# Ordering the prefix of a selective scan: each call of a block's preparation placed by itself between the units

## What was changed

The loop over the units is written out on every engine, and each call stands at a place of its own. On TensorE the step logits and B, C of a block become two calls (r_of, bc_of), the transpose of B and C (turn_bc) comes after other work and not right behind them, and the sums and projections stand elsewhere among the units. On GpSimd the weight quantisation of the feed-forward layer (least_magnitude, round_weights, scale_weights) and dt times x are moved. On ScalarE the magnitudes and some exp and log calls are moved, and the last copy of weights (keep_weights(2)) follows unit 23. On VectorE keep_sides, keep_bc, keep_weights and the softplus calls are moved, and the four scalings for the first drive all follow unit 23. The side tile of u is 128 columns wide for each tile and not 96. No call is left out; the split of the units' quarters between VectorE and GpSimd is the same.

```diff
-BEHIND = 2
-SIDE = slice(3 * QP, 6 * QP)
+SIDE = slice(2 * QP, 6 * QP)
...
-PROJECT = {1: (1, 0), 3: (1, 1), 7: (2, 0), 9: (2, 1), 14: (3, 0), 16: (3, 1)}
-SILU = {3: (1,), 10: (2,), 17: (3,)}
-LOGITS = {4: 1, 11: 2, 18: 3}
-DT_X = {5: 1, 12: 2, 19: 3}
-AT_TURN_W = (21,)
-AT_TURN_U = 20
-AT_FIRST_DRIVE = 21
...
-AT_QUANT = (2, 7, 10, 13)
-AT_ABS = 1
...
-            def r_and_bc(c):
+            def r_of(c):
 
                 pe.wait_ge(xc_ready, (c + 1) * NH)
-                if c == SEG - 1 and (SEG - 1, SEG) in SILU.values():
-                    pe.wait_ge(fir[1], NTAP * (SEG + 1))
                 if c < SEG:
                     zero_lags()
                 for half in range(NH):
                     last = r_half(c, half)
                 last.then_inc(r_done, 1)
+
+            def bc_of(c):
+
+                pe.wait_ge(xc_ready, (c + 1) * NH)
                 for half in range(NH):
                     last = bc_half(c, half)
                 last.then_inc(bc_done, 1)
...
-            for n in range(N_UNITS):
-                exponents_of(n)
-                if n == 0:
-                    pe.wait_ge(z_kept, NH)
-                    stay_warm(sum_bank, WARM_U)
-                if n >= BEHIND: sum_up(n - BEHIND)
-                if n % (2 * NH) == 0: turn_u_pair(n // (2 * NH))
-                if n in PROJECT: project(*PROJECT[n])
-                if n in LOGITS:
-                    if LOGITS[n] < SEG:
-                        add_zeros(WARM_LOGITS)
-                    else:
-                        turn_weights(0)
-                        turn_weights(1)
-                        pe.wait_ge(w_kept, 2)
-                    r_and_bc(LOGITS[n])
-                    turn_bc(LOGITS[n])
-                if n in AT_TURN_W: turn_weights(2)
-                if n == AT_TURN_U: turn_own_u()
-            sum_up(N_UNITS - 2)
+            exponents_of(0, 0)
+            exponents_of(0, 1)
+            pe.wait_ge(z_kept, NH)
+            stay_warm(sum_bank, WARM_U)
+            turn_u_pair(0)
+            exponents_of(1, 0)
+            exponents_of(1, 1)
+            project(1, 0)
+            exponents_of(2, 0)
+            exponents_of(2, 1)
+            sum_up(0)
+            exponents_of(3, 0)
+            exponents_of(3, 1)
+            project(1, 1)
+            sum_up(1)
+            exponents_of(4, 0)
+            exponents_of(4, 1)
+            turn_u_pair(1)
+            sum_up(2)
+            add_zeros(WARM_LOGITS)
+            r_of(1)
+            bc_of(1)
+            exponents_of(5, 0)
+            exponents_of(5, 1)
+            sum_up(3)
+            turn_bc(1)
+            exponents_of(6, 0)
+            exponents_of(6, 1)
+            sum_up(4)
+            exponents_of(7, 0)
+            exponents_of(7, 1)
+            project(2, 0)
+            exponents_of(8, 0)
+            exponents_of(8, 1)
+            sum_up(5)
+            sum_up(6)
+            exponents_of(9, 0)
+            exponents_of(9, 1)
+            turn_u_pair(2)
+            project(2, 1)
+            exponents_of(10, 0)
+            exponents_of(10, 1)
+            sum_up(7)
+            exponents_of(11, 0)
+            exponents_of(11, 1)
+            sum_up(8)
+            r_of(2)
+            sum_up(9)
+            bc_of(2)
+            exponents_of(12, 0)
+            exponents_of(12, 1)
+            add_zeros(WARM_LOGITS)
+            turn_u_pair(3)
+            turn_bc(2)
+            sum_up(10)
+            exponents_of(13, 0)
+            exponents_of(13, 1)
+            project(3, 0)
+            exponents_of(14, 0)
+            exponents_of(14, 1)
+            sum_up(11)
+            sum_up(12)
+            exponents_of(15, 0)
+            exponents_of(15, 1)
+            project(3, 1)
+            sum_up(13)
+            exponents_of(16, 0)
+            exponents_of(16, 1)
+            sum_up(14)
+            turn_u_pair(4)
+            exponents_of(17, 0)
+            exponents_of(17, 1)
+            sum_up(15)
+            turn_weights(0)
+            turn_weights(1)
+            exponents_of(18, 0)
+            exponents_of(18, 1)
+            sum_up(16)
+            pe.wait_ge(w_kept, 2)
+            r_of(3)
+            sum_up(17)
+            pe.wait_ge(w_kept, 2)
+            bc_of(3)
+            exponents_of(19, 0)
+            exponents_of(19, 1)
+            sum_up(18)
+            turn_bc(3)
+            exponents_of(20, 0)
+            exponents_of(20, 1)
+            turn_u_pair(5)
+            turn_own_u()
+            exponents_of(21, 0)
+            exponents_of(21, 1)
+            turn_weights(2)
+            sum_up(19)
+            exponents_of(22, 0)
+            exponents_of(22, 1)
+            sum_up(20)
+            exponents_of(23, 0)
+            exponents_of(23, 1)
+            sum_up(21)
+            sum_up(22)
             skip(0)
-            sum_up(N_UNITS - 1)
+            sum_up(23)
             turn_drive(0)
             turn_drive(1)
...
+            weights(2, 0)
+            weights(2, 1)
+            weights(3, 0)
+            weights(3, 1)
+            first_tap(1, 1)
+            magnitudes()
+            silu_table()
+            silu_x(1, 0)
+            silu_x(1, 1)
+            exp_tables()
+            weights(4, 0)
+            weights(4, 1)
+            exp_of(1, 0)
+            log_of(1, 0)
+            weights(5, 0)
+            weights(5, 1)
+            exp_of(1, 1)
+            log_of(1, 1)
+            weights(6, 0)
+            weights(6, 1)
+            weights(7, 0)
+            weights(7, 1)
+            first_tap(2, 0)
...
+            weights(17, 1)
+            silu_table()
+            silu_x(3, 0)
+            silu_x(3, 1)
+            exp_tables()
+            weights(18, 0)
+            weights(18, 1)
+            exp_of(3, 0)
+            exp_of(3, 1)
+            log_of(3, 0)
+            log_of(3, 1)
+            weights(19, 0)
+            weights(19, 1)
+            weights(20, 0)
+            weights(20, 1)
+            keep_own_u()
+            weights(21, 0)
+            weights(21, 1)
+            weights(22, 0)
+            weights(22, 1)
+            weights(23, 0)
+            weights(23, 1)
+            keep_weights(2)
 
             def seg_step(s):
...
+            clamp(1, 0)
+            clamp(1, 1)
+            keep_u_side(1)
+            keep_bc(1)
+            weigh(4, 1)
+            softplus(1, 0)
+            run_lag(1, 0)
+            softplus(1, 1)
+            run_lag(1, 1)
+            keep_sides(1)
+            weigh(5, 2)
+            weigh(6, 1)
+            weigh(7, 2)
...
+            clamp(2, 0)
+            clamp(2, 1)
+            weigh(11, 2)
+            softplus(2, 0)
+            keep_bc(2)
+            softplus(2, 1)
+            run_lag(2, 0)
+            run_lag(2, 1)
+            keep_sides(2)
+            keep_u_side(3)
+            weigh(12, 1)
+            later_taps(3, 0, (1,))
+            later_taps(3, 0, (2,))
+            later_taps(3, 0, (3,))
+            weigh(13, 2)
+            weigh(14, 1)
+            weigh(15, 2)
+            later_taps(3, 1, (1,))
+            later_taps(3, 1, (2,))
+            later_taps(3, 1, (3,))
+            keep_u_side(4)
+            weigh(16, 1)
+            weigh(17, 2)
+            keep_weights(0)
+            keep_weights(1)
+            clamp(3, 0)
+            clamp(3, 1)
+            weigh(18, 1)
+            softplus(3, 0)
+            softplus(3, 1)
+            keep_bc(3)
+            keep_b_tokens()
+            weigh(19, 2)
+            keep_u_side(5)
+            weigh(20, 1)
+            weigh(21, 2)
+            weigh(22, 1)
+            weigh(23, 2)
+            scale_first_u((0, 1))
+            scale_first_u((2, 3))
...
-            for n in range(N_UNITS):
-                if DT_X.get(n) == SEG: dt_times_x(SEG)
-                weigh(n)
-                if n == AT_QUANT[0]: least_magnitude()
-                if n == AT_QUANT[1]: round_weights(7)
-                if n == AT_QUANT[2]: round_weights(8)
-                if n == AT_QUANT[3]: scale_weights()
-                if DT_X.get(n, SEG) < SEG: dt_times_x(DT_X[n])
+            weigh(0, 1)
+            weigh(1, 2)
+            weigh(2, 1)
+            weigh(3, 2)
+            least_magnitude()
+            round_weights(7)
+            weigh(4, 1)
+            weigh(5, 2)
+            weigh(6, 1)
+            weigh(7, 2)
+            dt_times_x(1)
+            weigh(8, 1)
+            weigh(9, 2)
+            round_weights(8)
+            weigh(10, 1)
+            weigh(11, 2)
+            dt_times_x(2)
+            scale_weights()
+            weigh(12, 1)
+            weigh(13, 2)
+            weigh(14, 1)
+            weigh(15, 2)
+            weigh(16, 1)
+            weigh(17, 2)
+            weigh(18, 1)
+            dt_times_x(3)
+            weigh(19, 2)
+            weigh(20, 1)
+            weigh(21, 2)
+            weigh(22, 1)
+            weigh(23, 2)
```

(138 more changed lines are left out.)

## The program it belongs to

```python
xz = x @ W_in
x_branch, z = jnp.split(xz, 2, axis=-1)
xc = silu(causal_conv(x_branch, conv_w) + conv_b)      # 4 taps, each channel by itself
ssm = xc @ W_x                                         # B (16), C (16) and one step logit
dt = softplus(ssm[..., -1:] + dt_bias)
def step(h, inp):
    xt, dtt, Bt, Ct = inp
    h = h * jnp.exp(dtt[:, :, None] * A) + (dtt * xt)[:, :, None] * Bt[:, None, :]
    return h, einsum('bds,bs->bd', h, Ct)
y = (ys + xc * D) * silu(z) @ W_out
x = layernorm(x + y)
x = layernorm(x + fp4_ffn(x))
```

## Where the time went without the edit

| | us |
|---|---|
| median of 2 runs | 186.21 (185.95 to 186.46) |
| the profiled execution, its own time | 186.33 |
| its span on the slowest core (all cores: 182.7 to 184.3) | 184.3 |
| busy: PE, DVE, ACT, POOL | 165.7, 145.0, 133.0, 122.3 |
| 24 units x 8 exponent products (L508): busy | 35.8 |
| 24 units x 8 summing products (L523): busy | 25.4 |
| 48 exponentials of 128x1024 (L776): busy | 46.5 |
| 24 weightings on POOL (L1268): busy | 43.5 |

### Its profile

How to read it: one execution, slowest core, us unless ns; L and a number is a source line. 1 busy time by engine, 2 the same in 40 slices (tenths; PEclk the granted TensorE clock), 3 DMA queues, 4 the chain that set the end, 5 groups by cost and what they waited for, 6 DMA issues and landing times.

```text
span 184.3 us, 2685 instructions; the slowest of 8 cores (182.7 to 184.3 us)
## 1 busy us (share of the span) xinstructions
PE 165.7 (90%) x910; PEld 73.7 (40%) x910; DVE 145.0 (79%) x223; ACT 133.0 (72%) x208; POOL 122.3 (66%) x112
## 2 busy tenths in 40 slices
PE   7999989979999799779689999999999996989991
PEld 2432333322332332132224316655666541734670
DVE  0397998399988399947496759999999995989953
ACT  2139796996769987559896899999999980244340
POOL 3204899439995717995229764998899995573263
PEclk9999999999999999999999999999999999999999
DMA  4580000000000000000007000356358570000001
GB/s 92 191 215 27 0 0 4 0 0 2 4 2 0 0 4 0 2 0 4 0 18 136 24 4 0 52 101 92 101 86 104 102 101 8 0 0 4 0 0 57
DMA packets 4844, 7.07 MB, mean 38 GB/s; under 512 B 672, under 2 KB 2272, under 8 KB 4832
## 3 DMA queue, kind: packets, MB, share of 16 engines
q1 hardware_dynamic: 4544, 6.67, 18.9%
q10 hardware_dynamic: 288, 0.25, 0.4%
HBM read 6.62 MB, written 0.29 MB: 37 GB/s over the span
## 4 chain that ended last, share of the span: by engine, by line
PE 35%; DVE 7%; ACT 6%; POOL 6%; issue 4%; DMA 3%; POOLq 0%; ACTq 0%
PE kd_banks L580 11%; PE row_banks L508 6%; PE row_banks L565 4%; DMA xc<-c_stage 3%; PE kd_banks L523 3%; ACT u_scaled L832 2%; PE kd_banks L466 2%; PE kd_banks L565 2%; POOL weight L1268 2%; ACT weight L776 2%; ACT weight L823 1%; POOL hid L1255 1%; PE kd_banks L419 1%; DVE hid L1133 1%; POOL u L1228 1%
## 5 line engine op out<-in xcount | busy, mean ns | idle before, releaser
L1268 POOL TENSOR_TENSOR weight<-weight,u_side 128x512 f32<-128x512 f32 (+1 forms) x24 | 43.5, 1823 | 22.2 <-ACT weight L776 12.6
L776 ACT ACTIVATE weight<-row_banks 128x1024 f32<-128x1024 f32 x48 | 46.5, 1022 | 9.5 <-PE row_banks L508 9.3
L1284 POOL TENSOR_TENSOR dt<-lag,xc 128x512 f32<-128x512 f32 x31 | 39.2, 1298 | 6.5 <-DVE lag L1068 4.1
L1048 DVE TENSOR_TENSOR weight<-weight,kd_banks 128x1536 f32<-128x1536 f32 (+1 forms) x24 | 35.2, 1481 | 4.0 <-ACT weight L776 4.0
L508 PE MATMUL row_banks<-a_diag,lag 32*128 32x512 f32 x192 | 35.8, 639 | 1.2 <-ACT weight L776 1.2
L580 PE MATMUL kd_banks<-dt,packed 128*128 128x512 f32 x62 | 29.7, 599 | 0.3
L523 PE MATMUL kd_banks<-weight,b_sides 128*32 128x512 f32 x192 | 25.4, 603 | 3.1 <-POOL weight L1268 2.6
L1068 DVE TENSOR_TENSOR_SCAN lag<-weight,h,row_banks 128x512 f32<-128x512 f32 x22 | 26.7, 1258 | 0.0
L832 ACT ACTIVATE u_scaled<-u_tokens,b_tokens 128x256 f32<-128x256 f32 x54 | 23.0, 504 | 0.0
L823 ACT ACTIVATE weight<-dt,a_neg 128x512 f32<-128x512 f32 x32 | 21.2, 719 | 0.0
L975 DVE SCALAR_TENSOR_TENSOR xc<-kd_banks,packed,xc 128x512 f32<-128x512 f32 x24 | 17.9, 750 | 2.1 <-ACT xc L735 1.5
(11 more groups left out here) (152 smaller groups left out, 232.2 us busy)
## 6 DMA issues: line engine op xcount, KB each, us to landing
xc<-c_stage SPq DMA_DIRECT2D x16, 256.0 KB, 4.9
gate<-in_w_ffn SPq DMA_DIRECT2D x1, 560.0 KB, 3.4
pre_t<-in_x_pre SPq DMA_DIRECT2D x1, 512.0 KB, 6.8
pre_t<-in_x_pre SPq DMA_DIRECT2D x1, 257.5 KB, 4.6
seg_t<-in_x_seg SPq DMA_DIRECT2D x1, 257.5 KB, 3.8
x_res<-in_x_rows SPq DMA_DIRECT2D x1, 256.0 KB, 6.9
out<-out_rows SPq DMA_DIRECT2D x4, 64.0 KB, 1.6
w_in<-in_w_in ACTq DMA_DIRECT2D x1, 128.0 KB, 2.3
```

The source lines that it names most:

```text
L776: fn(weight[:, 2 * (n % N_RING) + two], row_banks[:, 2 * two:2 * two + 2].rearrange("p b t -> p (b t)"), ACT.Exp).then_inc(w_ready, 1)
L1048: V.tensor_tensor(w, w, by, ALU.mult).then_inc(v_weighted, 1)
L1268: G.tensor_tensor(w, w, by, ALU.mult).then_inc(p_weighted, 1)
L1284: G.tensor_tensor(prod_at(s, half), h_at(s, half), c_row_at(s), ALU.mult).then_inc(prod_ready, 1)
```

## Forecast, written ahead of the run

Between 22 and 112 us TensorE's order of work was taken to bound the kernel. The sum 3 + 0.8 + 2 - 0.7 - 1.2 = 3.9 us, off 186.2, gave 182.4 us, range 180.0 to 185.9.

## On the chip

The kernel now needs 4.2% less time.

The changed kernel takes 178.42 us (median of 9 runs, 178.01 to 179.01) against 186.19 us (8 runs): 7.8 us less, a ratio of 0.9583 with a 95% interval of 0.9565 to 0.9601. The forecast was 182.4 us, with a range from 180.0 us: right in its direction, half the size, and outside the range.

The account below looks back on a forecast made before the run.

Parts of the forecast that it names:

- the named waits: TensorE's waits for VectorE's copy of B and C (3.4 us), the copied transposed weights (0.8 us) and GpSimd (2.6 us).
- The transposes of B and C: On TensorE, they wait 3.4 us in three places for VectorE's copy; work placed between saves about 3 us.
- The logits of the last block: TensorE's product of the last block's step logits waits 0.8 us for copied transposed weights, which now come a unit earlier.
- GpSimd's earlier product of dt and x: This product and the weights' scaling fill GpSimd's gap ahead of unit 12, saving 2 of the sums' 2.6 us wait.
- The later first drive: At the end, four scalings follow VectorE's last unit; the first drive starts about 0.7 us later, which reaches the end.
- New waits: Waits the new order adds, such as block 2's later transpose of B and C ahead of the lag scans: 1.2 us.
- The way to the other side: Block 1's dt-x product follows GpSimd's units 6 and 7, delaying u's transpose; stalls of 1 to 2 us per block; 187 us.

Follow-up runs that it names:

- block 3's earlier preparation: Put back: the changed kernel with block 3's projections, first taps and later taps behind units 14 and 16 on TensorE, ScalarE and VectorE; 183.75 us, ratio 0.9867.

## Review

### Why the prediction was wrong

**The main cause.** The kernel became 7.8 us faster (186.19 to 178.42 us), and the largest part of it that the runs show is that TensorE's sums, which nobody waits for soon, moved from ahead of the calls that others wait for to behind them. With the sums alone put back to their old places in the changed kernel it took 184.87 us, 6.5 us more. In its profiled execution the stretch from the first exponents to the first drive was 5.3 us longer on the cores whose clock stayed full (90.2 against 84.9 us). A unit's sum takes 1.07 us. Standing ahead of a block's projection, it delayed ScalarE's first tap of that block: ScalarE waited 5.6 us for projections in five places before the change, 0.2 us after it, and 6.7 us with the sums put back. ScalarE's exponentials stand behind the tap and TensorE's next exponents behind them, so such a wait comes back to TensorE: with the sums put back, TensorE idled 5.2 us of that stretch and not 3.0, and its busy time was 3.0 us longer, of which 2.3 us in the exponent products (37.8 against 35.5 us), whose second four stand waiting for an exponential and count as busy. From the kernel before to the changed one, on core 3, ScalarE's idle time in the stretch fell from 17.8 to 11.3 us (92.3 less 74.5 busy, 85.0 less 73.7), and the stretch by 7.4 us. That the cost runs by way of the taps is read from these traces: the run moved a dozen sums at once, and moving only those ahead of the projections was not tried.

**The step that failed** is the first: that TensorE idles only where its next instruction waits, and that the worth of the change is the idle time that it fills in the named waits. That priced three waits (3 + 0.8 + 2 us) and gave the moved sums no worth but as filling. On core 3 TensorE's idle time fell from 8.9 us (92.3 less 83.4 busy) to 3.0 us (85.0 less 82.0), and its busy time by another 1.4 us, with the same products. Added up: waits of 3.0, 0.8 and 2.6 us went in the three named places; 1.2 us went that the forecast didn't name, in five waits of the next exponents for an exponential; 1.7 us of new waits came; and 1.4 us left the busy time, 0.3 us of it in the exponent products (35.8 to 35.5 us) and 0.3 us in the sums, the rest spread over smaller groups. That makes 7.3 of the 7.4 us, where the forecast had 3.9 us. The 2.6 us that it didn't price at all are the largest part of the difference. The Trainium skill says, in "Perfetto Trace Analysis", section "Identifying the Most-Contended Engine", that matmul busy time is no good measure of how near a kernel is to its limit, because matmuls are pipelined; the trace agrees that it is a poor one, with an unchanged amount of matmul work and 1.4 us less of busy time. The question to ask of each TensorE call was which engine waits for it, not only what it waits for.

**The transposes of B and C**, forecast to give about 3 us: right in mechanism. Their waits fell from 3.4 to 0.4 us. Put back alone, they cost 2.0 us (180.41 us), with 2.0 us of waits.

**The logits of the last block**, forecast at 0.8 us: their wait for the copied weights went, and one of 0.4 us for ScalarE's silu took its place.

**GpSimd's earlier product of dt and x**, forecast at 2 us: the sums' 2.6 us of waits went. With GpSimd's old order put back alone, the cost is 1.4 us (179.79 us).

**The later first drive** (the products that start the core's own scan), forecast to cost 0.7 us: it cost nothing. The forecast was worked out from four scalings of 0.56 us that had moved behind VectorE's last unit. Together they took 1.31 us and ended at 103.52 us, while TensorE was still busy with the last sum and started the drive at 103.72 us. The timeline of the changed kernel on its slowest core:

```profile
102.21 1.31 DVE L1211 TENSOR_SCALAR u_scaled<-u_tokens,b_tokens 128x256 f32<-128x256 f32 x4
...
102.72 1.06 PE L511 MATMUL kd_banks<-weight,b_sides 128*32 128x512 f32 x8
...
103.72 1.10 PE L553 MATMUL row_banks<-packed,u_scaled 128*128 128x128 f32 x8
```

**New waits**, forecast at 1.2 us: there are some (0.7 us for VectorE's weighting, 0.5 us for the sides of B, 0.9 us for silu, of which 0.4 was there before), 1.7 us together, and they were outweighed.

**The way to the other side**, a stall of TensorE behind the later product of dt and x for block 1, shows as no wait of TensorE in the changed kernel. The sum had a slip too small to matter: 186.2 less 3.9 is 182.3, not 182.4.

**What the prediction didn't consider at all** is how far the parts depend on each other. TensorE's new order alone took 193.09 us and GpSimd's alone 189.75 us, both slower than before; the new orders of ScalarE, VectorE and GpSimd without TensorE's took 200.77 us. Undone one at a time, the transposes, GpSimd's order, the sums and block 3's earlier preparation cost 2.0, 1.4, 6.5 and 5.3 us, 15.2 us in sum for a gain of 7.8. They are no shares of it: undoing any one leaves the others in places chosen for what is gone. So 6.5 us is what the sums are worth beside the rest of the new order; by themselves in the kernel before they were not run. Of the 5.3 us of block 3, about 3.5 are the order itself with its wait of 2.4 us, as a core with a full clock shows (88.4 against 84.9 us from the first exponents to the first drive); the halved clock behind that wait cost seven of the eight cores another 1.5 to 1.7 us.

### What to carry to other kernels

On an engine that feeds others, place first what another engine waits for next, and let the work with slack (here sums that read from a ring of four buffers) trail by one more step or bunch up where the engine would wait anyway; look for it in the *other* engines' idle time, as its own busy share hardly shows it. Don't judge a joint reordering by trying one engine's list alone, and don't add up terms that were each found by undoing one part. A long wait on TensorE can cost more than its length, here up to 1.7 us more behind one of 2.44 us, so a new order is worth checking for its longest single wait as much as for their sum, and on every core, as the same wait did not cost every core the same.

### What the runs showed of the hardware

The granted clock of TensorE stayed full between the first exponents and the first drive through waits of up to 1.1 us before the change and 0.7 us after it, on all eight cores. Behind one wait of 2.55 us (GpSimd's new order alone, core 3) it stood at 0.63 over 3 us, and eight summing products took 1.94 us instead of 1.06. With only TensorE's order put back, where transposes of B and C wait up to 4.1 us, a core's mean over the whole span fell to between 0.953 and 0.965. The Trainium skill says in "TensorE: Matmul & The Clock Gate", section "HAM oscillation — how this bites in real kernels", that waits between bursts of products make the next burst start at the halved clock; the trace of GpSimd's order alone agrees, with 1.94 against 1.06 us for the same eight products.

The length of the wait alone does not settle it. With block 3's preparation put back, all eight cores wait 2.44 us at the same place in one execution: on seven the clock over the 3 us from the end of the wait was 0.50 to 0.70, on core 5 it was 1.00, and the six transposes behind the wait took 0.85 us there and 1.51 us on core 3. With the sums put back, all eight cores have a wait of 1.35 us ahead of the last transpose of B and C: on seven the clock stayed full, on core 4 it stood at 0.50 from 93 to 96 us, and its stretch to the first drive took 91.8 us and not 90.2.
